# GpSimd's weight and bias loads cut into pieces, ten more buffers for weight blocks, and fewer semaphore waits on TensorE

### Which function is being tuned?

```python
def attn(x, W_w, W_b, proj_w, proj_b, ln_g, ln_b, rpb):   # per batch element: s=2048, d=1024, 16 heads of 64
    q, k, v = split(x @ W_w.T + W_b)
    a = q @ k.T / sqrt(1024) ; a = where(causal, -inf, a) + rpb[rel_idx]
    o = softmax(a) @ v
    y = x + (o @ proj_w.T + proj_b)
    return layernorm(y) * ln_g + ln_b

def weight_quant(w):
    scale = 1 / clip(mean(abs(w)), 1e-5)
    return clip(round(w * scale), -1, 1) / scale

def ffn(x, w_gate, w_up, w_down):                         # inner size 4096
    gate = silu(bitlinear(x, w_gate)); up = bitlinear(x, w_up)
    return bitlinear(gate * up, w_down)                   # bitlinear: 8-bit rows times weight_quant(w)

x = x + layernorm(attn(layernorm(x)))
x = x + layernorm(ffn(layernorm(x)))
```

### Which lines change?

- GpSimd: in pair `hp` the `wqk_bf` of pair `hp + 2` is loaded in four pieces, one behind the normalisation of each quarter, where it was one load at the end of pair `hp - 1`; its last piece is now issued behind the last quarter of pair `hp`, and TensorE first reads it behind the first quarter of pair `hp + 1`. The bias of the next pair comes in two pieces behind the first two quarters, and its mask is added behind the third. `wproj_bf` comes in eight pieces behind the quarters of pairs 1 and 2, where it was one load of 2048 KB ahead of the pairs.
- Weight stream: ten more block buffers may be used (six in the unused part of `oT` until each pair's q is written, now for longer, and four in the part of `v_sb` whose pairs are done); 33 blocks are kept between sum and rounding, where 22 were, so 11 loads of 512 KB fall away. The means are taken at groups 29, 132 and 222, where it was 29, 142 and 230.
- TensorE: the wait for an exponential ahead of scores and "small" is left out where an earlier wait has already covered it.
- ScalarE waits, ahead of each pair's first q from pair 2 on, for the last use of the block buffer that the q overwrites.

```diff
--- before.py
+++ after.py
@@ -62,13 +62,13 @@
         return [(kind, mat, i) for i in blocks]
 
-    kept = {2: range(24, 32), 1: range(24, 32), 0: range(26, 32)}
+    kept = {2: range(19, 32), 1: range(20, 32), 0: range(24, 32)}
     again = {m: [i for i in range(32) if i not in kept[m]] for m in range(3)}
     return (some("sum", 2, range(32)) + some("sum", 1, range(10))
             + some("quant", 2, kept[2]) + some("quant", 2, again[2])
             + some("sum", 1, range(10, 32)) + some("sum", 0, range(10))
-            + some("quant", 1, kept[1]) + some("quant", 1, again[1][:12])
-            + some("sum", 0, range(10, 32)) + some("quant", 1, again[1][12:])
+            + some("quant", 1, kept[1]) + some("quant", 1, again[1][:10])
+            + some("sum", 0, range(10, 32)) + some("quant", 1, again[1][10:])
             + some("quant", 0, kept[0]) + some("quant", 0, again[0])), kept
 
@@ -106,6 +106,11 @@
 
 
+Q_ENDS = (44, 66, 88, 110, 128, 150)
+V_STARTS = (58, 84, 106, 126)
+V_END = 150
+
+
 def slot_usable(k, u):
 
@@ -113,7 +118,9 @@
         row_written = min(v for v in QUANTS if UNITS[v][1] == 0 and UNITS[v][2] // 4 == k - 4)
         return u >= U_EARLY + 6 and last_use(u) < row_written
-    return last_use(u) < U_EARLY + 10
+    if k < 18:
+        return last_use(u) < Q_ENDS[k - 12]
+    return u >= V_STARTS[k - 18] and (k > 18 or last_use(u) < V_END)
 
 
@@ -121,7 +128,7 @@
     slot, before, turn, last, count = {}, {}, {}, {}, {}
     for u in loads:
-        k = min([k for k in range(18) if slot_usable(k, u)], key=lambda i: last.get(i, -NU + i))
+        k = min([k for k in range(22) if slot_usable(k, u) and last.get(k, -1) < u], key=lambda i: last.get(i, -NU + i))
         slot[u], before[u] = k, last.get(k)
         count[k] = count.get(k, 0) + 1
@@ -130,11 +137,11 @@
             of = AT[("sum",) + UNITS[u][1:]]
             slot[u], turn[u] = slot[of], turn[of]
-    return loads, slot, before, turn
-
-
-LOADS, SLOT, BEFORE, TURN = block_slots()
-MEAN_AT = (29, 142, 230)
+    return loads, slot, before, turn, last
+
+
+LOADS, SLOT, BEFORE, TURN, SLOT_END = block_slots()
+MEAN_AT = (29, 132, 222)
 FIRST_PROJ = PER_PAIR * (NP - 1) + 11
 UP_AT = PER_PAIR * (NP - 1) + 6
...
@@ -313,6 +320,7 @@
                                      ("x1b", [128, D], F32, 4), ("pb_bc", [128, D], F32, 4), ("xq_tm", [128, D], BF16, 2),
                                      ("xq_fm", [128, 2, 8, 128], BF16, 2)])
+        region(offset["v_sb"], [("chunk_v", [128, 4, D], F32, 4)])
         last_pair = offset["v_sb"] + (NP - 1) * NT * 128 * 2
         s2 = region(last_pair, [("gu", [128, INNER], F32, 4)])
...
@@ -372,14 +380,15 @@
             return ring[RING[("proj", t)]][:, fh, :] if t < 2 else ps_pj[fh][:]
 
-        def slot_free(E, item):
+        def slot_free(E, item, exps_seen=0):
 
             before = RING_BEFORE[item]
                 E.wait_ge(a_xtr, NT)
             elif before[0] == "scores":
-                E.wait_ge(a_exp, before[1] + 1)
+                if before[1] + 1 > exps_seen:
+                    E.wait_ge(a_exp, before[1] + 1)
             elif before[0] == "small":
                 E.wait_ge(a_sm, before[1] + 1)
@@ -387,6 +396,8 @@
         def held(u):
             k = SLOT[u]
+            if k >= 18:
+                return chunk_v[:, k - 18, :]
             return chunk[:, k, :] if k < 4 else chunk_more[:, k - 4, :] if k < 12 else chunk_q[:, k - 12, :]
 
@@ -431,6 +442,8 @@
                     E.wait_ge(v_xn, NT)
                     E.wait_ge(t_v, NT)
+                elif SLOT[u] >= 18:
+                    E.wait_ge(t_pv, PER_PAIR * (SLOT[u] - 17))
                 n = LOADS.index(u)
                 if n >= U_EARLY:
@@ -538,15 +551,19 @@
             own = Own(p_own)
 
-            def load_qk(hp):
-                E.dma_start(out=wqk_bf[:, hp % 2, :, :, :].rearrange("p a b c -> p (a b c)"), in_=wqk[hp, :, :]
-                            ).then_inc(l_wqk[hp % 2], 16)
-
-            def load_bias(hp):
-                for s in range(2):
+            def load_qk(hp, quarters=(0, 1, 2, 3)):
+                for i in quarters:
+                    E.dma_start(out=wqk_bf[:, hp % 2, i // 2, 4 * (i % 2):4 * (i % 2) + 4, :].rearrange("p a b -> p (a b)"),
+                                in_=wqk[hp, :, i * 512:(i + 1) * 512]).then_inc(l_wqk[hp % 2], 16)
+
+            def load_bias(hp, heads=(0, 1)):
+                for s in heads:
                     E.dma_start(out=w2[64 * s:64 * s + 64, hp % 2, :],
                                 in_=AP(rpb_dram.tensor, (2 * hp + s) * R + S - 128, [[1, 64], [1, S + 64]])
                                 ).then_inc(l_w2[hp % 2], 16)
+
+            def load_proj(hp):
+                E.dma_start(out=wproj_bf[:, hp, :], in_=wprojT[hp * 128:(hp + 1) * 128, :]).then_inc(l_wp, 16)
 
             def mask_bias(hp):
@@ -592,7 +609,6 @@
             E.wait_ge(t_sm, small_done(0, 3))
             load_qk(2)
-            E.dma_start(out=wproj_bf[:], in_=AP(wprojT.tensor, 0, [[D, 128], [128 * D, 8], [1, D]])).then_inc(l_wp, 16)
             for hp in range(NP):
                 for qd in range(4):
@@ -602,17 +618,22 @@
                         rstd(1, mv1, rs1, v_mv1, p_rs1)
                     normalize(4 * hp + qd)
-                    if qd == 1 and hp >= 1 and hp + 1 < NP:
+                    if 1 <= hp and hp + 1 < NP and qd == 2:
                         mask_bias(hp + 1)
-                if hp + 2 < NP:
-                    E.wait_ge(t_s, PER_PAIR * (hp + 1))
-                    load_bias(hp + 2)
-                if hp + 3 < NP:
-                    E.wait_ge(t_sm, small_done(hp + 1, 3))
-                    load_qk(hp + 3)
+                    if 1 <= hp and hp + 2 < NP:
+                        if qd == 0:
+                            E.wait_ge(t_sm, small_done(hp, 3))
+                        load_qk(hp + 2, (qd,))
+                    if 1 <= hp and hp + 1 < NP and qd < 2:
+                        if qd == 0:
+                            E.wait_ge(t_s, PER_PAIR * hp)
+                        load_bias(hp + 1, (qd,))
+                    if hp in (1, 2):
+                        load_proj(4 * (hp - 1) + qd)
                 if hp == NP - 3:
 
                     E.wait_ge(t_pv, PER_PAIR * (NP - 2))
+                    unit_done(E, SLOT_END[18])
                     E.dma_start(out=xr[:], in_=x_in[0:128, :]).then_inc(l_first, 16)
                     E.dma_start(out=pb_bc[:], in_=AP(projb_row.tensor, 0, [[0, 128], [1, D]])).then_inc(l_first, 16)
@@ -680,10 +701,10 @@
                 mm.then_inc(t_v, 1)
 
-            def small(n):
+            def small(n, exps_seen=0):
                 kind, a, f = SMALL[n]
                 if n >= 8:
-                    slot_free(E, ("small", n))
+                    slot_free(E, ("small", n), exps_seen)
                 elif n >= 2:
                     E.wait_ge(a_sm, n - 1)
@@ -692,7 +713,7 @@
                 if a == 0:
                     E.wait_ge(a_xtr, 4 * f + 4)
-                E.wait_ge(l_wqk[a % 2], 16 * (a // 2 + 1))
+                E.wait_ge(l_wqk[a % 2], 64 * (a // 2 + 1))
                 for kc in range(8):
                     mm = E.matmul(small_bank(n), wqk_bf[:, a % 2, "qk".index(kind), kc, :],
@@ -715,7 +736,7 @@
                 n, j = columns(gg)
                 q0 = qd * 512 + j
-                slot_free(E, ("scores", gg))
+                slot_free(E, ("scores", gg), gg - LAG)
                 if first_of_quarter(gg):
                     E.wait_ge(a_sm, small_done(hp, qd))
@@ -789,9 +810,9 @@
                     second_half(w - 1)
                     for n in SMALL_AT.get(w - 1, []):
-                        small(n)
+                        small(n, w)
                     if w - 1 == FIRST_PROJ:
-                        E.wait_ge(l_wp, 16)
+                        E.wait_ge(l_wp, 16 * NP)
                         E.wait_ge(p_o, 4 * NP - 3)
                         project(0, 0)
@@ -1083,6 +1104,7 @@
             E.wait_ge(l_first, 32)
             E.wait_ge(t_pv, PER_PAIR * (NP - 1))
+            unit_done(E, NU - 1)
             norm_of_x(0)
             add_proj(0, 0)
@@ -1174,9 +1196,8 @@
                 cols = slice(f * 512, (f + 1) * 512)
                 if kind == "q":
-                    if a == 2 and f == 0:
-
-                        unit_done(E, U_EARLY + 9)
+                    if a >= 2 and f == 0:
+                        unit_done(E, SLOT_END[12 + a - 2])
                     E.activation(oT[:, a, cols], small_bank(n), AF.Identity, bias=wbq_sb[:, a:a + 1], scale=1.0 / 32.0
                                  ).then_inc(a_sm, 1)
```

More of the change, by code:

```diff
@@ L253, in build @@
                                                      sem("a_rec"), sem("a_osb"), sem("p_o"))
-        l_ch, v_wu, v_c1, s_st = sems("l_ch", 18), sem("v_wu"), sem("v_c1"), sems("s_st", 4)
+        l_ch, v_wu, v_c1, s_st = sems("l_ch", 22), sem("v_wu"), sem("v_c1"), sems("s_st", 4)
```

(4 more changed lines are left out.)

### What did one profiled run look like?

How to read it: one execution, slowest core, us unless ns; L and a number is a source line. 1 busy time by engine, 2 the same in 40 slices (tenths; PEclk the granted TensorE clock), 3 DMA queues, 4 the chain that set the end, 5 groups by cost and what they waited for, 6 DMA issues and landing times.

```text
span 1263.1 us, 26882 instructions; the slowest of 8 cores (1246.7 to 1263.1 us)
## 1 busy us (share of the span) xinstructions
PE 1168.8 (93%) x9298; PEld 568.9 (45%) x9350; DVE 744.4 (59%) x1138; ACT 592.2 (47%) x775; POOL 232.7 (18%) x354
## 2 busy tenths in 40 slices
PE   1999989899899988999999999999999999999985
PEld 0444445455455554444444444444444444444432
DVE  3564667555564774746656756665765675566531
ACT  1474878788789887631332233133133223323320
POOL 4331021010211112200220221221121022112101
PEclk9999999999999999999999999999999999999997
DMA  9999899985999888315547556455655745655464
GB/s 212 291 286 169 253 258 314 267 251 159 267 270 252 259 249 256 102 34 142 134 126 190 135 123 178 139 137 141 161 132 133 191 127 143 158 148 139 114 167 133
DMA packets 199810, 231.79 MB, mean 184 GB/s; under 512 B 92144, under 2 KB 166000, under 8 KB 199680
## 3 DMA queue, kind: packets, MB, share of 16 engines
q1 hardware_dynamic: 193104, 210.88, 60.2%
q0 software_dynamic: 5520, 14.99, 6.8%
q10 hardware_dynamic: 1056, 4.19, 0.9%
HBM read 200.85 MB, written 16.91 MB: 172 GB/s over the span
## 4 chain that ended last, share of the span: by engine, by line
PE 71%; DMA 19%; DVE 5%; issue 3%; ACT 1%; SPq 1%; POOL 1%; DVEq 0%; POOLq 0%; ACTq 0%
PE ps_g L813 16%; PE ps_u L816 16%; PE ps_dn L845 16%; DMA chunk<-wgT 7%; PE ring L697 4%; PE ps_pj L779 4%; DMA x_sb<-x 3%; PE ps_v L679 3%; DMA chunk_more<-wgT 3%; DMA chunk<-wuT 3%; PE ps_o L750 3%; PE ps_den L753 2%; PE ring L726 2%; PE ring L736 2%; DMA chunk_more<-wuT 2%
## 5 line engine op out<-in xcount | busy, mean ns | idle before, releaser
L1219 ACT ACTIVATE p_sb<-ring 128x1024 bf16<-128x1024 f32 (+1 forms) x320 | 262.7, 911 | 70.4 <-PE ring L736 58.7
L813 PE MATMUL ps_g<-wg_sb,xq_fm 128*128 128x512 fp8e4 x1024 | 241.9, 379 | 2.9 <-DVE gu L1031 2.7
L816 PE MATMUL ps_u<-wu_sb,xq_fm 128*128 128x512 fp8e4 x1024 | 241.9, 379 | 0.0
L1267 ACT ACTIVATE g_act<-ps_g,rsg 128x512 bf16<-128x512 f32 x128 | 87.0, 682 | 297.0 <-PE ps_u L816 291.4
L845 PE MATMUL ps_dn<-wd_sb,gq_fm 128*128 128x512 fp8e4 x960 | 221.9, 379 | 1.3 <-ACT ob L1284 1.3
L1031 DVE TENSOR_TENSOR gu<-g_act,ps_u 128x512 f32<-128x512 bf16 x128 | 87.6, 684 | 204.1 <-ACT g_act L1267 203.7
L750 PE MATMUL ps_o<-p_sb,v_sb 64*64 64x512 bf16 (+3 forms) x1280 | 186.7, 353 | 13.6 <-issue 9.7
L753 PE MATMUL ps_den<-p_sb,ones_bf 64*64 64x512 bf16 (+3 forms) x1280 | 185.0, 352 | 7.2 <-issue 5.3
L813 PEld LDWEIGHTS ps_g<-wg_sb,xq_fm 128*128 128x128 bf16 x1024 | 99.6, 98 | 124.7 <-issue 6.1
L816 PEld LDWEIGHTS ps_u<-wu_sb,xq_fm 128*128 128x128 bf16 x1024 | 100.2, 98 | 120.8
L845 PEld LDWEIGHTS ps_dn<-wd_sb,gq_fm 128*128 128x128 bf16 x960 | 93.8, 98 | 114.8 <-issue 1.8
(11 more groups left out here) (135 smaller groups left out, 1245.7 us busy)
## 6 DMA issues: line engine op xcount, KB each, us to landing
wd_sb<-wd_q SPq DMA_DIRECT2D x126, 512.0 KB, 4.6
chunk<-wgT SPq DMA_DIRECT2D x37, 512.0 KB, 6.1
chunk<-wuT SPq DMA_DIRECT2D x28, 512.0 KB, 6.3
chunk_more<-wuT SPq DMA_DIRECT2D x28, 512.0 KB, 6.3
chunk_more<-wdT SPq DMA_DIRECT2D x24, 512.0 KB, 6.3
chunk_more<-wgT SPq DMA_DIRECT2D x21, 512.0 KB, 6.7
chunk<-wdT SPq DMA_DIRECT2D x20, 512.0 KB, 9.3
x_sb<-x SPq DMA_DIRECT2D x16, 512.0 KB, 11.6
```

The lines of the kernel that those rows point to most:

```text
L813: E.matmul(ps_g[k % 2][:], xq_fm[:, t % 2, kc, :], wg_sb[:, kc, k * 512:(k + 1) * 512], start=(kc == 0), stop=(kc == 7))
L816: mm = E.matmul(ps_u[k % 2][:], xq_fm[:, t % 2, kc, :], wu_sb[:, kc, k * 512:(k + 1) * 512], start=(kc == 0), stop=(kc == 7))
L1219: E.activation(p_sb[:, gg % 4, :, 0:n], ring[RING[("scores", gg)]][:, :, 0:n], AF.Exp, scale=1.0).then_inc(a_exp, 1)
L1267: E.activation(g_act[:, k % 2, :], ps_g[k % 2][:], AF.Silu, scale=rsg[:, t:t + 1]).then_inc(a_silu, 1)
```

### How long did it take before?

| | |
|---|---|
| median of 3 runs | 1268.48 us (1266.97 to 1270.0) |
| the profiled execution | 1264.71 us, slowest core's span 1263.1 us |
| spans of cores 0 to 7 | 1258.1, 1248.9, 1263.1, 1256.8, 1248.4, 1260.8, 1255.6, 1246.7 us |
| granted TensorE clock of cores 0 to 7 | 0.989, 0.993, 0.987, 0.989, 0.993, 0.991, 0.986, 0.992 |
| busy on core 2 | TensorE 93%, VectorE 59%, ScalarE 47%, GpSimd 18% |
| core 2, 100 to 160 us | TensorE 53.94 of 60 us busy, clock 0.94, DMA 0.82 |
| core 2, 160 to 220 us | TensorE 54.98 of 60 us busy, clock 0.97, DMA 0.98 |
| core 2, 400 to 460 us | TensorE 54.82 of 60 us busy, clock 1.00, DMA 0.90 |
| core 2, 720 to 1263 us | TensorE 522.92 of 543 us busy, clock 0.99, DMA 0.57 |

### What was expected?

TensorE itself was taken as the bound where the change acts. From 1268.5 us, gains of 2 + 12 + 3 + 3 = 20 us and a loss of 13 us gave 1261.5 us, with a range of 1247 to 1277 us.

### Did it help?

Slower: a run takes 2.1% more time than it did.

| | before | after |
|---|---|---|
| ratio after to before, undisturbed executions beside each other | 1 | 1.0209, 95% interval 1.0155 to 1.0264 |
| undisturbed executions timed | 1267.89 us (median of 6) | 1294.6, 1297.56, 1301.37 us |
| slowest core's span in the profiled execution | 1263.1 us | 1296.0 us |
| FFN's first matmul, core 2 | 525.0 us | 558.0 us |
| FFN's first matmul, mean of 8 cores | 517.6 us | 550.8 us |

A forecast was written before the change was run, and what follows sets the result against it.

The forecast's parts named there:

- the shorter weight stream is worth little: Ahead of the FFN: 11 loads fall away, but the stream already ended before the attention; its earlier end gains 2 us.
- The last piece comes too late, at five pairs: Last `wqk_bf` piece, issued at 273.6 us, lands 5.5 us later; TensorE wants it at 276.5: 2.6 us waiting each, 13 us.
- The clock would give 3 us back: In the attention stretches with TensorE's "issue" waits, where the clock is 0.94 to 0.97: a gain of 3 us.
- The "issue" waits come from bursts of GpSimd's loads, and pieces would save 12 us: TensorE's idle time some ten microseconds behind a pair's end, when bias and `wqk_bf` loads come together; pieces gain 12 us.
- The left-out waits for exponentials are worth 3 us: TensorE in the attention: dropping the waits for exponentials gains 3 us.
- The rival of the forecast: Pieces land as late as 9 us; TensorE waits 6 us at 5 pairs (30 us), gains 18: about 1280 us; slower 0.26.

### Why was the prediction wrong?

The forecast was faster, 1261.5 us; the undisturbed executions took 1294.6 to 1301.37 us, 2.1% (1.6 to 2.6%) more than before.

**The main cause** is the last of the four `wqk_bf` pieces. It is issued behind the normalisation of a pair's last quarter, and TensorE wants it a few us later, behind the next pair's first quarter. TensorE waited for it five times, 23.6 to 28.7 us a core, and ran the matmuls behind each wait at a lower clock. With this last piece issued one quarter earlier and all else kept, the waits were gone and the time went from 1.0209 to 1.0033 (1.0001 to 1.0065) of the time before; with the later pieces put into the kernel before and nothing else, the time was 1.0229 (1.0182 to 1.0277).

Point by point:

- *TensorE bounds the attention, the FFN behind it takes 738 us and is left alone, and the shorter weight stream is worth little.* Right. The FFN took 738.0 us after the change too. The stream's last rounding begins at 492.9 us on core 2, far ahead of 558.0 us.
- *The last piece comes too late, at five pairs.* The mechanism was named, with the right place and number; it was mis-sized. The sum had 5.5 us from issue to landing, 2.6 us of waiting and 13 us in all. The lead was right: it had 2.9 us between issue and first use, and on core 2 these were 1.6 to 2.8 us. The landing time was not. On core 2 the piece issued at 221.77 us ended the wait at 231.6 us, and the one issued at 396.72 us landed after 6.3 us; the view of transfers has 9.7 us for the first, which shared GpSimd's queue with a `wproj_bf` piece, and a mean of 7.5 us for the five. The waits were 3.69 to 7.16 us, 25.8 us together. Scaling a transfer's time with its bytes failed: a quarter of a load that landed in 13.3 us took from about half to nearly three quarters of that time beside the stream. The Trainium skill (DMA: Bandwidth & Descriptors, Anatomy of one DMA — SWDGE (gpsimd) path) has a fixed 2.0 us and then bytes over 436 GB/s, for 128 KB about 2.3 us by estimate; this trace doesn't agree for a piece beside a busy stream (DMA share 0.89 or more while each of the five was under way), and the measured 6.3 to 9.7 us decide.
- *The clock would give 3 us back.* It took more away. Behind a wait of 3.69 us the granted clock was 0.57 over 6 us, where it had been 1.00, and on core 2 the 5 x 16 matmuls behind the waits took 29.0 us instead of 18.1, so 11.0 us more. Over the whole attention and all cores TensorE's busy time for the same matmuls rose by a mean of 6.8 us. The sum had no price for the clock on its loss side. The Trainium skill (TensorE: Matmul & The Clock Gate, Part 1: The HAM clock gate) gives TensorE two levels, 1.2 GHz when idle and 2.4 GHz when busy; the trace agrees, as every granted clock recorded on core 2 is 0.5 or 1.0 of full speed.
- *The "issue" waits come from bursts of GpSimd's loads, and pieces would save 12 us.* This is the step that failed on the gain side. All of TensorE's idle time in the attention other than for `wqk_bf` fell by a mean of 3.1 us, and with the last piece in time and the first loads whole the kernel was no faster than before. The waits are TensorE's own instruction fetches coming late. They stand behind fixed numbers of instructions, 256 or multiples of it apart (496 of 496 counted), and 663 of 670 end 1.0 to 1.8 us after the landing of a 16 KB fetch, where chance would give one in ten. The Trainium skill (Runtime: NRT & Kernel Launch, Instruction fetch mechanics) says an engine's instructions arrive in blocks of 256, fetched by DMA; the trace agrees in the spacing. It calls the cost of crossing a block mostly hidden; in the kernel before 309 of 386 fetches in the attention ended no wait of 0.7 us or more, and the other 77 ended waits of up to 4.1 us, 15.7 us a core.
- *What of GpSimd's bursts is right.* They do have a part in these waits. Six of the twelve waits of 0.7 us or more on core 2 lay behind a pair's end, where the forecast saw them; the other six did not. Of the fetches that came behind 4 us in which GpSimd's packets took over a tenth of the DMA engines' time, 34 of 85 ended a wait, of the others 43 of 301. But pieces spread this traffic: with the last piece moved earlier 125 fetches met it and 54 of these ended a wait, of the others 31 of 251, so the waits became more (85 for 77) and not fewer. This is a coincidence in time and not a test, as the DMA engines were also fuller ahead of the late fetches (share 0.94 against 0.76 in the kernel before). Why one fetch is late and not another stays open.
- *The left-out waits for exponentials are worth 3 us.* Alone they were worth nothing, 1.0013 (0.9990 to 1.0037). With the pieces and buffers in place, their absence was worth 0.6%: 0.9999 without them, 1.0058 (1.0035 to 1.0081) with them back. Why the surroundings decide this is not settled.
- *Not in the sum:* the first loads in pieces held up the values' weights `wv_bf`, which TensorE waited for by 2.5 to 5.4 us a core (1.5 us at most before); the attention began 6.3 us later on core 2, 3.7 us on the mean of the cores. With these loads whole again the wait was 1.2 us at most.

The rival of the forecast, pieces landing as late as 9 us, was nearly what came, but it too was priced without the clock, and with gains of 18 us that the runs don't show: with the last piece in time and the first loads whole, the change made no difference (0.9999, interval 0.9968 to 1.0030).

### What carries over to other kernels?

A load cut into pieces is as late as its last piece: compare, in the trace, when that piece can be issued with when it is first read, and take the landing time from transfers of its own size beside the same traffic, not a share of a larger one's. Here one quarter more of lead, 16 to 23 us, removed all waits. Price a wait of a few us on TensorE with the matmuls behind it at the lower clock; on core 2 that added 43% (11.0 to 25.8 us). Before idle time named "issue" is put down to something near it in time, count the engine's instructions up to it on several cores, and look for fetches of instructions that land just before it ends. A fixed count at moving times is not enough, as the same work stands there too; here the spacing by 256, and a count that stayed when wait instructions were left out, told the two apart. Check first that a core's records are complete: a missing record looks like idle time.

### What did the runs show of the hardware?

- 128 KB converted from float32 to bfloat16 on the way, issued by GpSimd beside a stream that kept the DMA engines' share at 0.89 or more, landed in 6.3 to 9.7 us on core 2; the whole 512 KB had taken a median of 13.3 us.
- After 3.69 us of waiting TensorE's granted clock was 0.57 over the next 6 us and 0.89 over the 15.8 us behind them; in the stretch ahead of the wait it was 1.00.
- TensorE's waits for nothing visible came to a mean of 19.7 us a core before the change. All 496 of 0.7 us or more on cores with complete records stand a multiple of 256 TensorE instructions apart, to within 3, and 663 of 670 end 1.0 to 1.8 us after a 16 KB fetch of instructions has landed. Leaving out semaphore waits moved the matmul counts (1355 to 1370, 2050 to 2078, 2745 to 2785) and left the instruction counts (3003, 4540 and 6076, to within 1).
